# Interleaving four groups of positions in the per-head q and k of a decoder layer, with stepped operand reads in place of short runs in the shuffle

**Trace summary.** The page is one execution under the profiler, slowest core; times in us unless marked ns, Lnnn a source line. Parts: engine busy times, 40 slices in busy tenths (PEclk is TensorE's granted clock), DMA queues, the critical chain, the costliest instruction groups (busy, mean ns, idle before and its releaser), DMA issues.

```text
span 279.0 us, 3649 instructions; the slowest of 8 cores (269.3 to 279.6 us)
## 1 busy us (share of the span) xinstructions
PE 183.4 (66%) x1340; PEld 118.0 (42%) x1340; DVE 168.0 (60%) x283; ACT 148.6 (53%) x211; POOL 62.5 (22%) x70
## 2 busy tenths in 40 slices
PE   0202093999995269993298978629996559807980
PEld 0201062338753146761155535326764448703430
DVE  0121299895540036874168724796799689988773
ACT  5004190979790474665035208885768543718482
POOL 7001078255610000053003003530020000060422
PEclk9999998699999577999579979966998797975997
DMA  5434975749967974857675489214300000000003
GB/s 150 116 100 118 287 231 136 201 95 254 326 73 115 254 90 66 249 62 93 89 144 139 92 200 313 109 41 86 138 2 0 0 0 2 0 1 0 0 34 116
DMA packets 75673, 31.57 MB, mean 113 GB/s; under 512 B 60358, under 2 KB 66566, under 8 KB 75016
## 3 DMA queue, kind: packets, MB, share of 16 engines
q1 hardware_dynamic: 75656, 31.34, 46.4%
HBM read 22.95 MB, written 2.10 MB: 90 GB/s over the span
## 4 chain that ended last, share of the span: by engine, by line
SPq 29%; DVE 21%; DMA 14%; PE 14%; ACT 10%; issue 7%; POOL 3%; ACTq 0%; POOLq 0%; DVEq 0%
SPq L383 16%; DMA work<-in_x 7%; SPq L408 6%; DVE parts L1246 5%; DMA rawb<-in_w2T 5%; PE ps_y L1699 3%; DVE work L1237 3%; DMA rawb<-in_w1T 3%; SPq L353 2%; DVE parts L1263 2%; SPq L368 2%; ACT parts L643 2%; PE ps_x L1718 2%; PE ps_o L1648 2%; DVE bvs L1300 2%
## 5 line engine op out<-in xcount | busy, mean ns | idle before, releaser
L1183 DVE TENSOR_REDUCE nmax<-ps_x 128x2 f32<-128x512 f32 (+1 forms) x24 | 16.0, 687 | 15.5 <-PE ps_x L1576 12.2
L1699 PE MATMUL ps_f<-ctxb,w 128*128 128x256 f16 x128 | 19.2, 320 | 5.6 <-DVE work L1237 3.2
L543 POOL TENSOR_TENSOR parts<-qkn,parts 128x256 f16<-128x256 f32 x8 | 10.8, 1411 | 46.9 <-ACT parts L643 46.8
L497 POOL TENSOR_TENSOR sm<-sm,halves 128x1 f32<-128x1 f32 (+1 forms) x14 | 8.8, 625 | 55.5 <-DVE sm L1075 39.8
L654 ACT ACTIVATE q8a<-rawb 128x2048 int8<-128x2048 f32 x8 | 15.3, 1909 | 11.1 <-DMA rawb<-in_w1T 10.9
L676 ACT ACTIVATE q8a<-rawb,wsc 128x2048 int8<-128x2048 f32 x8 | 16.0, 2002 | 8.3 <-DMA rawb<-in_w1T 5.9
L1699 PEld LDWEIGHTS ps_f<-ctxb,w 128*128 128x128 fp8e4 x128 | 14.3, 114 | 10.3 <-DVE work L1237 3.8
L551 POOL TENSOR_TENSOR work<-work,rows 128x1024 f32<-128x1024 f32 x3 | 8.1, 2702 | 46.7 <-ACT rows L643 46.7
L1246 DVE TENSOR_REDUCE parts<-work 128x256 f32<-128x3072 f32 (+1 forms) x4 | 14.7, 3673 | 4.9 <-ACT work L839 4.9
L590 POOL TENSOR_TENSOR wv<-rawb,wv 128x2048 f16<-128x2048 f32 x2 | 8.2, 4082 | 41.4 <-ACT wv L643 41.4
L784 ACT ACTIVATE qkn<-ps_y 128x512 f32<-128x512 f32 x12 | 7.1, 594 | 18.3 <-PE ps_y L1617 16.9
(11 more groups left out here) (247 smaller groups left out, 491.9 us busy)
## 6 DMA issues: line engine op xcount, KB each, us to landing
rawb<-in_w2T SPq DMA_DIRECT2D x8, 1024.0 KB, 8.0
rawb<-in_w1T SPq DMA_DIRECT2D x5, 1024.0 KB, 9.4
work<-qkn SPq DMA_DIRECT2D x48, 64.0 KB, 2.4
wp<-wv SPq DMA_DIRECT2D x12, 128.0 KB, 2.4
ox<-parts SPq DMA_DIRECT2D x24, 64.0 KB, 2.1
xin<-in_x SPq DMA_DIRECT2D x2, 512.0 KB, 8.4
ctxb<-in_ctxT SPq DMA_DIRECT2D x2, 512.0 KB, 11.2
rawb<-in_WvT SPq DMA_DIRECT2D x1, 1024.0 KB, 12.9
```

The source lines that it names most:

```text
L1183: dve.tensor_reduce(dst, ps_x[:, (3 * u + s) % 2].rearrange("p (g k) -> p g k", g=heads), AX.X, ALU.max).then_inc(d_mx, 1)
L1699: last = mm(banks[j % len(banks)][:, i * S:(i + 1) * S], w1[:, kt, ht * P:(ht + 1) * P], xqT[c][:, part, kt], start=(kt, part) == (0, 0), ...
```

**Timings so far.**

| what | value |
|---|---|
| time, median of 3 | 285.48 us |
| profiled execution, span of its slowest core | 279.6 us |
| spans of the 8 cores | 269.3 to 279.6 us |
| busy share PE / DVE / ACT / POOL | 64 / 60 / 53 / 22 % |
| DMA packets, of them under 512 bytes | 75673, 60358 |
| share of the chain that ended last: SyncE's queue issuing DMAs | 30 % |
| of it line 383, the shuffle of q and k | 16 % |

**Task.**

```python
# x, ctx: (16, 256, 512); 16 heads of 32; one decoder layer, layer norms after each part
x = layernorm(x + guided_window_attention(x, G))
qh = (x @ Wq.T + bq).reshape(B, 16, 256, 32)      # a plain reshape: head n holds tokens 16n .. 16n+15,
kh = (ctx @ Wk.T + bk).reshape(B, 16, 256, 32)    # its position is (token % 16) * 16 + (feature // 32)
vh = (ctx @ Wv.T + bv).reshape(B, 16, 256, 32)
s = einsum('bhqd,bhkd->bhqk', qh, kh) * 32 ** -0.5    # causal
o = softmax(s) @ vh
x = layernorm(x + o.reshape(B, 256, 512) @ Wp.T + bp)
x = layernorm(x + ffn(x))     # quantised linear 512 -> 2048, depthwise conv of 3, silu, linear 2048 -> 512
```

**Patch.** The q and k of a head pair are laid out with four groups of positions innermost: the columns of `qx` and `kx` become (8 head pairs, 128 positions, 4), where the 4 are (head of the pair, half). A shuffle DMA then moves runs of 128 f16 values (256 bytes) in place of 32 (64 bytes). To have these runs, the projection matmuls read their moving operand in a permuted order of tokens: the innermost step is 8 values. The score matmuls read both of their operands, weights and moving, with a step of 4 values. The copies out of PSUM write 32 values in a row where they wrote 8. The attention output is permuted by the read of `on`, and its writes into `osp` are contiguous, where before the read was contiguous and the write stepped. The number of DMAs, matmuls and waits stays.

```diff
-            qx.append(w[0:96, 0:2048].bitcast(F16).rearrange("p (h q) -> p h q", q=P))
-            kx.append(w[0:96, 2048:4096].bitcast(F16).rearrange("p (h q) -> p h q", q=P))
+            qx.append(w[0:96, 0:2048].bitcast(F16).rearrange("p (h q s) -> p h q s", q=P, s=4))
+            kx.append(w[0:96, 2048:4096].bitcast(F16).rearrange("p (h q s) -> p h q s", q=P, s=4))
...
-        kn, qn = [[... .rearrange("p (k g t i) -> p k g t i", k=2, t=DT, i=8)
+        kn, qn = [[... .rearrange("p (k h t r) -> p k h t r", k=2, t=DT, r=32)
...
         def head_rows(t, hd):
-            return t[0:96, 2 * hd:2 * hd + 2].rearrange("p T q -> p (T q)")
+            s = 2 * (hd % 2)
+            return t[0:96, hd // 2, :, s:s + 2].rearrange("p q T -> p T q")
 
         def half_rows(t, hd, T):
-            return t[0:96, 2 * hd + T]
+            return t[0:96, hd // 2, :, 2 * (hd % 2) + T]
 
         def as_positions(t):
-            return t.rearrange("p (T c i) -> p T c i", T=2, c=C)
+            return t.rearrange("p (T c i) -> p T i c", T=2, c=C)
 
         def by_positions(t):
-            return t.rearrange("p (T i) c -> p T c i", T=2)
-
-        def by_halves(t):
-            return t.rearrange("p (g i) -> p g i", i=8)
+            return t.rearrange("p (T i) c -> p T i c", T=2)
+
+        def by_blocks(t):
+            return t.rearrange("p (h r) -> p h r", r=32)
+
+        def block_order(t):
+            return t.rearrange("p (h s i) -> p h i s", s=4, i=8)
...
-                        sp.dma_start(dst[32 * r:32 * r + 32, :, 32 * c:32 * c + 32],
-                                     src[32 * c:32 * c + 32, part].rearrange("p g t i -> p g (t i)")
+                        sp.dma_start(dst[32 * r:32 * r + 32, :, 32 * c:32 * c + 32].rearrange("p h q s -> p h (q s)"),
+                                     src[32 * c:32 * c + 32, part].rearrange("p h t r -> p h (t r)")
                                      ).then_inc(landed, 16)
...
-                        last = act.activation(dst[:, 0, :, j], by_halves(src[:, n * S:(n + 1) * S]),
+                        last = act.activation(dst[:, 0, :, j], by_blocks(src[:, n * S:(n + 1) * S]),
...
-                        last = stt(dst[:, 1, :, j], by_halves(src[:, n * S:(n + 1) * S]), bias[:, j:j + 1],
+                        last = stt(dst[:, 1, :, j], by_blocks(src[:, n * S:(n + 1) * S]), bias[:, j:j + 1],
...
                             last = mm(bank[:, n * S:(n + 1) * S], w[:, l, kt, ft * P:(ft + 1) * P],
-                                      src[:, r, kt], start=(kt, m) == (0, 0), stop=(kt, m) == (DT - 1, 2))
+                                      block_order(src[:, r, kt]), start=(kt, m) == (0, 0),
+                                      stop=(kt, m) == (DT - 1, 2))
```

More of the change, by code:

```diff
@@ L155, in decoder_layer @@
         qkn = sb("qkn", [P, B, 2048])
-        kn, qn = [[qkn[:, b, 1024 * i:1024 * i + 1024].bitcast(F16).rearrange("p (k g t i) -> p k g t i", k=2, t=DT, i=8)
+        kn, qn = [[qkn[:, b, 1024 * i:1024 * i + 1024].bitcast(F16).rearrange("p (k h t r) -> p k h t r", k=2, t=DT, r=32)
                    for b in range(B)] for i in range(2)]
```

**Forecast.** The prediction took SyncE's single queue of DMAs to bound the kernel where the change acts. Its terms: 285.5 - 9 (shuffle) - 1 (attention output writes) + 4 (score weights) + 1 (projection reads) = 280.5 us, range 272 to 290.

**Outcome.** Slower: a run takes 16.1% more time than it did.

The changed kernel takes 331.07 us (median of 6 runs) where the kernel before took 285.66 us beside it: a ratio of 1.1609, 95% interval 1.1552 to 1.1665. It is slower by 45 us, outside the range that was predicted. Times are medians of all runs of a kernel, while each ratio with its interval compares only the runs in a kernel's faster state; for the kernel before, as it ran beside the experiments, that is two runs of seven, 279.53 and 282.88 us, with 284.8 us as the median of all.

A forecast was written before the change was run, and what follows sets the result against it.

The forecast's parts named there:

- the term for the projections' stepped moving reads: Projection matmuls of q and k: no profile row, most fall where PE has slack, so 1 us was allowed.
- The rival: Projections: stepped moving operands stream at half speed, about 100 ns more per matmul, time 290 us; chance of slower 0.24.
- The 5 us for the stepped weights of the score matmuls: Score matmuls: some 128 stepped weight reads at 40 ns more, 5 us, about 4 on the path since PE is full.
- The gain of the shuffle: SyncE's DMA queue, 72.6 to 140 us: quartered packets recover some 11 us, about 9 usable by the second sequence's scores.
- the attention output's writes: Writes of the attention output, 1401 ns for 256 elements: a few tenths of a microsecond cheaper each, 1 us on the path.
- a bit under half: Share of the five long shuffle waits in SyncE's queue, 24.8 us together, counted as recovered: some 11 us.

**Why the prediction was wrong.**

The main cause of the result: the projections of q and k read their moving operand with a step of 8 f16 values (16 bytes), and TensorE then takes 440 ns for 256 columns where it took about 109 ns. That is 192 matmuls and some 63 us more (192 x 0.33 us) of TensorE. Put alone into the kernel before, this read gave 331.3 us, the time of the whole change (331.1 us); taken alone out of the changed kernel, it left 268.5 us, against 284.8 us before. Not all of the 63 us reached the time in the kernel before: by an estimate, the 20 us in which TensorE stood idle ahead of the two sequences' scores take up their part and leave 43, where 46.5 were measured.

- **The step that failed was the term for the projections' stepped moving reads: most of them fall where TensorE has slack, so 1 us.** Alone, in the kernel before, they cost 46.5 us, and 62.6 us in the changed one. The forecast had no row for such a read and put one of its smallest terms where it had the least knowledge. The bound was at hand: 192 matmuls times whatever one costs more, against the slack that the stretches showed, 11 us before the first scores and 9 us before those of the second sequence. Even at half speed, 192 x 0.107 us, about 20 us, would have used the slack up. Measured, TensorE was busy without a gap from 64 to 180 us in the changed kernel.
- **The rival had the right mechanism and the wrong size.** It said that stepped moving operands stream at half speed, with 290 us as the time. Half speed is what the scores' step of 4 values costs in long runs at a granted clock of 1.00 (four matmuls of 128 columns in 0.46 us for 0.23 us). The projections' step of 8 values costs a factor of four: 12 matmuls in 5.28 us for 1.31 us. It also charged only 96 of the 192 projection matmuls, those ahead of the first k shuffle and those of the last q. At 330 ns each in place of its 100 these add 22 us, which makes 312 us; the other 96, which it put at nothing, cost 330 ns each as well. The forecast gave a slower kernel a chance of 0.24, which is low for an operand that no row priced.
- **A rule on steps does not hold here.** The Trainium skill, on the page "SBUF — State Buffer", section "Door 1: The DMA port swizzle", says that one can stride for free up to 8 bf16 values, one 16-byte line; measured, a step of 8 f16 values costs the factor of four, and the same passage's other sentence, that each access that crosses to a new line pays, is the one that held. The Trainium skill, on the page "Advanced Engine Details and Errata", section "SBUF Cachelines", asks for two hits on a line to hide the latency, and with a step of 4 values there are two: measured at a granted clock of 1.00, that one costs a factor of 2 in a run of 128 (0.46 us for 0.23 us) and 1.25 in a run of 4 (1.64 us for 1.31 us). What agrees is the order: step 2 is free at 109 ns, and a new line with each value is the slow case.
- **The 5 us for the stepped weights of the score matmuls, 4 of them on the path, was wrong.** It took the output projection's 151 ns for a stepped weight load and charged the difference to the path. The longer load did not set the pace: with only the weights stepped, four score matmuls of 128 columns took 0.23 us, 57 ns each, and with nothing stepped the same four took 0.23 us. What the scores did pay was their moving operand: 128 matmuls, by an estimate from the paces at a granted clock of 1.00, 11.4 us (64 of 256 columns at 230 ns for 110, and 64 of 128 at 115 ns for 57), and by the busy time of their groups 30.1 us for 20.3. Some 3.3 us of that showed in the times when the step was taken away with the projections' read contiguous, where the runs just overlap (263.0 to 268.9 us without the step, 268.2 to 269.2 with it). So a net term of about 4 us for the scores was near what was measured, for a reason that the forecast did not have; that is luck.
- **The gain of the shuffle had the right sign and was sized too small.** The forecast was 10 us (9 for the shuffle, 1 for the attention output's writes). With both stepped reads taken away, the kernel took 265.1 us for 284.8, a gain of 12 to 22 us by the interval. With the projections' read contiguous, the last of the 48 shuffle DMAs was issued at 122.0 us in place of 137.4, the longest stood 2.8 us in the queue in place of 6.8, and the second sequence's scores started at 127.1 us in place of 139.9, with no wait of TensorE for them. The 1 MB loads had stayed, and still the long stands went almost whole, where "a bit under half" of them was counted as recovered. The writes of the attention output fell from 1401 to 664 ns, more than the few tenths counted; how the gain divides between the two was not run.
- **And the time showed none of that gain.** With the stepped projection read alone, and the 64-byte runs of before, the kernel took 331.3 us; with all of the change, 331.1 us. In neither does an instruction wait for a shuffle DMA: the shuffles had bounded the kernel only as long as TensorE had time to wait for them (9.0 us in the kernel before). In the changed kernel the chain that ended last is 9% SyncE's queue and 53% TensorE. The changed kernel also pays for the scores' step, and how its gains and that cost add up to nothing there was not taken apart.
- **The fallen clock is a companion, not the cause.** The granted clock was 0.50 (1.2 GHz) through most of the projections of the changed kernel, after a stretch at 1.00 in which they were just as slow (12 in 5.00 us at 1.00, 37 in 15.00 us at 0.50). It does cost the matmuls whose read is fast: with a step of 2 values 12 took 2.56 us at 0.50 and 1.31 us at 1.00, and with the projections contiguous again 24 took 5.23 us at 0.52 and 48 took 5.24 us at 1.00.

**What to carry to other kernels.**

A layout that saves DMA packets by giving TensorE a stepped moving operand moves the price to TensorE, in every matmul that reads it: multiply first the count of matmuls by the worst pace that isn't excluded, and hold that against the engine's idle time in the stretch. Keep the moving operand contiguous, or in short contiguous runs with jumps (109 ns here with runs of 4 values), and put the step into the weights (a step of 4 values did not change the pace here) or into the reads of the copies. When an operand's read has no row in the profile, that is a reason for a wide range, not for a small term.

**What the runs showed that was not expected.**

- A matmul with a moving step of 16 bytes goes at the same pace at both levels of the granted clock: 5.28 us for 12 of 256 columns at 1.00 and at 0.50, so something other than TensorE's own clock sets it.
- Beyond 16 bytes the price hardly grows: 440 to 460 ns for 256 columns at a step of 8 values, 458 to 460 ns at 16.
- A step of 4 values in a run of 128 cost only at the upper level of the clock: four matmuls of 128 columns took 0.46 us for the contiguous 0.23 at 1.00, and 0.44 us for 0.43 at 0.50.
- A step of 4 values costs 137 ns in inner runs of 4, whose passes come back to the same 32 bytes, and about 225 ns in a run of 128, both at a granted clock of 1.00. That recently read lines are still at hand would explain it; this was argued, not run.
- TensorE was busy for all of the 15 us from 127 to 142 us in the changed kernel, with a stepped moving operand, and the granted clock was 0.50 there.
- Turning the step of the attention output from the f16 write to the f32 read took ScalarE's copy of 256 elements from 1401 to 664 ns and GpSimd's from 1409 to 800 ns.
